# VectorE's order within a group of the second convolution: independent products moved between dependent pairs

## The diff under test

V2 and the difference t - d (`inv`) are put ahead of u; p8 (the second product into `pw`) goes behind `scaled`; the gate product into `big` goes between a0 and a; and the two halves of `mu` go one between a and ua, one behind ua. With that both halves of `mu` and the gate product stand ahead of `soft`; before, the halves stood behind it. The number of instructions and their shapes stay. V_OPS, the order in which the semaphore counts, follows.

```
-        V_OPS = ("m0", "u", "V2", "D", "p4", "V4", "p8", "V8", "p16", "x", "y", "nb", "b", "a0", "a", "ua", "gf",
-                 "mu_r", "mu_i", "hb", "h")
+        V_OPS = ("m0", "D", "V2", "u", "p4", "V4", "p8", "V8", "p16", "x", "y", "nb", "b", "a0", "gf", "a", "mu_r", "ua",
+                 "mu_i", "hb", "h")
...
                     stt(big, gl[m][:, 2], 0.1, gl[m][:, 1], ALU.mult, ALU.mult)
+                    dve.wait_ge(s["ahead_did"], ahead_did(st, "d"))
+                    tt(inv, t_, d_, ALU.subtract)
+                    squared("t2")
+                    stt(V2, d_, -2.0, quad, ALU.mult, ALU.add)
                     after("m0")
                     dve.wait_ge(s["ahead_did"], ahead_did(st, "bx_i"))
                     tt(u, big, u, ALU.mult)
-                    squared("t2")
-                    dve.wait_ge(s["ahead_did"], ahead_did(st, "d"))
-                    stt(V2, d_, -2.0, quad, ALU.mult, ALU.add)
-                    tt(inv, t_, d_, ALU.subtract)
                     after("V2")
                     tt(pw, t_, V2, ALU.mult)
...
                     stt(V4, d2, -2.0, quad, ALU.mult, ALU.add)
-                    after("V4")
-                    tt(pw, pw, V4, ALU.mult)
                 if st.on(-2):
...
                     V.tensor_tensor(scaled, psV[:, 0:G * P // 2], rstd_e, ALU.mult).then_inc(s["scaled"], 1)
                 if st.on():
+                    after("V4")
+                    tt(pw, pw, V4, ALU.mult)
                     squared("V4q")
...
                     stt(a0, t_, -1.0, beta, ALU.add, ALU.mult)
+                    tt(pair(big), pair(gl[m][:, 0]), both(beta), ALU.mult)
                     after("a0")
                     tt(pw, pw, a0, ALU.subtract)
+                    dve.wait_ge(s["own_did"], own_did(st, "p4"))
+                    tt(mu[:, :, re], m_[0], m_[1], ALU.subtract)
                     after("a")
                     tt(pair(ua), pair(u), both(pw), ALU.mult)
-                    tt(pair(big), pair(gl[m][:, 0]), both(beta), ALU.mult)
+                    tt(mu[:, :, im], m_[2], m_[3], ALU.add)
                 if st.on(1):
...
                 if st.on():
-                    dve.wait_ge(s["own_did"], own_did(st, "p4"))
-                    tt(mu[:, :, re], m_[0], m_[1], ALU.subtract)
-                    tt(mu[:, :, im], m_[2], m_[3], ALU.add)
                     after("mu_i")
                     tt(big, big, mu, ALU.mult)
```

More of the change, by code:

```diff
@@ L1587, in conv1 @@
                     tt(u, big, u, ALU.mult)
[L1588 to L1591, removed]
                     after("V2")
```

## The computation

```
def _L1_conv_ref(x_ri, ...):                       # x_ri: layer-normed x, 2 x 128 x 128 x 64
    forget_gate = sigmoid(x_ri @ Wf + bf + 2.0)
    input_gate  = sigmoid(x_ri @ Wi + bi)
    delta       = softplus(x_ri @ Wd + bd) * 0.1
    A, B = fft2 of padded 7x7 kernels, A scaled
    Bx   = B * x                                   # complex product
    inp  = delta * input_gate * Bx
    def step(h, _):
        return fg_r * (A h)_r + inp_r, fg_i * (A h)_i + inp_i
    h, _ = scan(step, 0, None, length=16)
    return concat([h_r, h_i])
x = x + _L1_conv_ref(_ln_c(x), ...)
```

## The kernel as it stood

| what | value |
|---|---|
| median of 3 runs | 1376.7 us |
| profiled execution: time, span | 1374.39 us, 1372.6 us |
| 900 to 1000 us: VectorE, GpSimd, ScalarE, TensorE busy | 93.73, 79.76, 74.55, 73.52 us |
| granted TensorE clock, 900 to 1000 us, 1000 to 1100 us | 0.72, 0.73 |
| eight gate products (L902) of one gate, quickest and slowest of those looked at | 1.16 us, 2.08 us |
| VectorE waiting for ScalarE's square (L1573 <- L1206), 900 to 1200 us | 4.3 us in 8 waits |
| TensorE waiting for `soft` (L897 <- L1632), 900 to 1200 us | 23.0 us in 17 waits |

### Profiler output for the unedited kernel

How to read it: one execution, slowest core, us unless ns; L and a number is a source line. 1 busy time by engine, 2 the same in 40 slices (tenths; PEclk the granted TensorE clock), 3 DMA queues, 4 the chain that set the end, 5 groups by cost and what they waited for, 6 DMA issues and landing times.

```text
span 1372.6 us, 24033 instructions
## 1 busy us (share of the span) xinstructions
PE 1047.8 (76%) x6287; PEld 793.6 (58%) x6287; DVE 1017.6 (74%) x1727; ACT 921.2 (67%) x1753; POOL 727.8 (53%) x833
## 2 busy tenths in 40 slices
PE   6999999988999999999857225777767677665433
PEld 4888888866777777777735213544444454443211
DVE  3776666653777776777554458999999999998972
ACT  4666666643788887888666746777677777776640
POOL 4333333322455555555331127788788778877601
PEclk9999999987999999999876657676686777777556
DMA  3222222222344443443364001222222222229100
GB/s 77 52 61 59 59 59 60 62 62 46 84 101 93 92 92 77 92 92 71 68 124 59 19 16 43 59 54 46 61 54 46 54 61 46 54 54 153 39 11 6
DMA packets 331203, 86.28 MB, mean 63 GB/s; under 512 B 326122, under 2 KB 330776, under 8 KB 331160
## 3 DMA queue, kind: packets, MB, share of 16 engines
q1 hardware_dynamic: 329928, 85.13, 29.1%
q0 software_dynamic: 512, 0.53, 0.2%
q10 hardware_dynamic: 720, 0.12, 0.0%
HBM read 60.30 MB, written 25.43 MB: 62 GB/s over the span
## 4 chain that ended last, share of the span: by engine, by line
PE 43%; ACT 18%; DVE 17%; issue 11%; POOL 6%; DMA 2%; SPq 1%; ACTq 1%; POOLq 0%; DVEq 0%
PE bank L739 9%; PE bank L718 8%; PE bank L902 5%; DVE bank L1570 5%; PE bank L685 3%; ACT L1074 3%; ACT L1073 3%; PE bank L728 3%; DVE zone L1573 3%; PE bank L704 3%; PE bank L695 2%; PE bank L649 2%; PE bank L715 2%; DVE bank L1573 2%; DVE zone L1570 2%
## 5 line engine op out<-in xcount | busy, mean ns | idle before, releaser
L518 POOL TENSOR_TENSOR zone<-zone 128x512 f32<-128x512 f32 x128 | 133.7, 1045 | 189.4 <-ACT zone L960 182.7
L511 POOL TENSOR_TENSOR zone<-zone 128x512 f32<-128x512 f32 x128 | 135.6, 1059 | 114.7 <-DVE zone L1365 70.7
L528 POOL TENSOR_TENSOR zone<-zone 128x512 f32<-128x512 f32 x64 | 81.2, 1269 | 186.0 <-DVE zone L1400 186.0
L902 PE MATMUL bank<-Wgblk,zone 128*128 128x128 f32 x768 | 174.6, 399 | 0.0
L902 PEld LDWEIGHTS bank<-Wgblk,zone 128*128 128x128 f32 x768 | 150.1, 291 | 35.8 <-issue 35.8
L718 PE MATMUL bank<-zone 64*128 64x128 f32 x1024 | 150.5, 288 | 0.0
L718 PEld LDWEIGHTS bank<-zone 64*128 64x128 f32 x1024 | 125.8, 190 | 37.8 <-issue 37.8
L649 PE MATMUL bank<-ident,zone 128*128 128x128 f32 x384 | 64.9, 296 | 98.8 <-POOL zone L518 47.8
L739 PE MATMUL bank<-zone 128*128 128x64 f32 x1024 | 131.8, 286 | 10.3 <-ACT zone L1013 10.3
L739 PEld LDWEIGHTS bank<-zone 128*128 128x128 f32 x1024 | 129.2, 205 | 11.3 <-ACT zone L1013 11.3
L1377 DVE TENSOR_REDUCE zone<-zone 128x8 f32<-128x512 f32 x128 | 86.9, 679 | 51.7 <-ACT zone L950 51.7
(11 more groups left out here) (220 smaller groups left out, 2602.1 us busy)
## 6 DMA issues: line engine op xcount, KB each, us to landing
zone<-in_x SPq DMA_DIRECT2D x192, 128.0 KB, 2.4
zone<-x_d SPq DMA_DIRECT2D x128, 128.0 KB, 2.3
head_d<-zone SPq DMA_DIRECT2D x64, 128.0 KB, 2.0
zone<-head_d SPq DMA_DIRECT2D x64, 128.0 KB, 2.5
x_d<-zone SPq DMA_DIRECT2D x64, 128.0 KB, 2.1
out<-zone SPq DMA_DIRECT2D x64, 128.0 KB, 2.1
zone<-in_L_ffn_weight SPq DMA_DIRECT2D x8, 512.0 KB
A<-in_L_ffn_weight SPq DMA_DIRECT2D x4, 512.0 KB
```

The source lines that it names most:

```text
L511: nc.gpsimd.tensor_tensor(flat(r.dst[m]), flat(r.src[m]), across(r.stats[m][:, 1, :]), ALU.subtract)\
L518: nc.gpsimd.tensor_tensor(flat(r.dst[m]), flat(r.dst[m]), across(r.stats[m][:, 4, :]), ALU.mult)\
L902: mm = nc.tensor.matmul(o[:, c], xT[m][:, c], Wgblk[:, w, :], start=False, stop=i == G - 1)
```

## On the chip

New time over old: 1.0087, so slower.

The changed kernel takes 1388.4 us (1384.85 to 1393.9), the kernel before, run beside it, 1375.93 us: ratio 1.0087, 95% interval 1.0044 to 1.013, so about 12 us slower. The profiled execution takes 1385.43 us, its span is 1383.6 us.

The account below looks back on a forecast made before the run. Pace set by the ring through three engines, or by VectorE's order where gate products are quick; an equal mix gives 15.5 against about 14.8 us, 0.7 us more for some 31 groups, 22 us: 1397 us, between 1372 and 1422.

Parts of the forecast that it names:

- the direction: Whole kernel: slower by over 1% given chance 0.68, within 1% 0.22, faster by over 1% 0.10.
- The ring: Second convolution, VectorE waiting through three engines: closed after 15.4 us; about a microsecond of slack with quicker gate products.
- the stretch from V8 to `soft`: Part of the ring on VectorE: to grow from 5.0 to about 6.6 us, less two broken pairs there.
- the price of the halves in their new place: Both halves of `mu`, moved ahead of `soft` into the ring's stretch from V8: 1.89 us together.
- Slow groups: Groups of the second convolution with slow gate products: about 17.0 us each after the change.
- middling group: Group of the second convolution with middling gate products: about 15.2 us after the change.
- the mix of groups: Granted clock 0.72 read as a mix of slow, middling, quick (about 14.2 us); equal one gives 15.5 against about 14.8 us.
- the broken pairs: VectorE's order: four dependent pairs broken up, about 0.1 us each, 0.4 us per group, 12 us over 32 groups if it paces.
- VectorE's own order: Second convolution: sets about 14.6 us a group where quicker gate products leave the ring slack.

## Review

### Why the prediction came out, and where its steps missed

**What was right: the direction and its cause.** The time rose by 12 us because both halves of `mu` went ahead of the instruction `soft`, which releases the bank for TensorE's gate products. Put back behind `soft`, with all the rest of the change kept, the kernel took 1366.99 us; with these halves alone moved in the kernel before it took 1390.63 us. The ring that the prediction named (`soft`, gate products, transposes, ScalarE's copy, square of V4, V8, `soft`) had had slack in 15 of 25 groups, where V8 did not wait for ScalarE's square; after the change V8 waited in all 25, 1.94 us in the mean in place of 0.21, and the stretch from V8 to `soft` had grown from 4.98 to 5.71 us. With ScalarE's squares put ahead of its copies, so that V8 no longer stood behind TensorE, that wait was gone and the changed order of VectorE took 1373.93 us; GpSimd's instructions then held over half of the critical chain from 900 to 1200 us and the gate products 2.0% of it, where they had held 35.9%. The direction came out, but not by as much as the prediction thought likeliest: it favoured a rise of more than 1%, and the ratio is 1.0087.

**Missed in size: the price of the halves in their new place.** The prediction took 1.89 us for the two, their price behind `soft`, and so a stretch of 6.6 us from V8 to `soft`. It grew to 5.71 us. The two halves lasted 1.14 us together in the mean, and 0.41 to 0.42 us each where GpSimd was idle beside them: how long such an instruction lasts depends on what GpSimd does at the place where it stands. Slow groups (gate products 7.6 us or more from first to last) therefore took 15.92 us in the mean and not 17.0. The six groups with gate products of 6.2 to 6.3 us took 14.3 us in the mean, from 13.9 to 15.2; the prediction had 15.2 us for a middling group.

**Missed the other way: the mix of groups.** The prediction took slow, middling and quick gate products in equal shares. They were slow in 15 of 25 groups, against 9 of 25 before, with the clock granted at 0.65 to 0.68 in place of 0.72 to 0.73, and in none of the 25 groups of either kernel were all three sets quick (none took less than 5.8 us). The two misses partly offset each other, and so it is luck that a mean group took 15.40 us against 15.5 forecast; as a mean group before was 14.98 us and not 14.8, the rise was 0.42 us and not 0.7, 13 us and not 22.

The clock by itself is not the cause. With the halves of `mu` put back it was as low (0.71, 0.67, 0.65), and yet the gate products took 6.86 us in the mean (7.23 in the changed kernel) and the kernel was 21 us quicker. With the halves alone moved it was 0.72, 0.71, 0.69, the gate products were slow in 8 of 25 groups, no more than before (7.14 us in the mean of all groups, against 6.80), and the kernel was as slow as the changed one. Why they were slow in more groups of the changed kernel no run settles. An estimate from the mean groups (slow ones 15.40 us before and 15.92 after, the others 14.74 and 14.61): six more slow groups in 25 are worth 0.16 to 0.31 us of the rise of 0.42 us.

**The saving was there, and was lost in the wait.** The prediction gave 12 us over 32 groups to the broken pairs (an independent instruction put between two of which the second waits for the first), but only where VectorE's order sets the pace. With V2 and the difference t - d ahead of u and p8 behind `scaled`, and nothing else, the kernel took 1366.59 us, 10 us less than before. In the changed kernel, VectorE arrived earlier at V8 and waited there for a square that TensorE held up. The other half of the change made this gain all but worthless: with both halves of `mu` ahead of `soft` the kernel took 1388.4 us with the early moves and 1390.63 us without them.

**The reason given for that saving was too narrow.** With these early moves alone, VectorE's stretch from `m0` to the sums (L1358), which holds `m0`, u, V2, the difference and p4, the first product into `pw`, fell by 0.57 us in the mean (2.98 to 2.41 us); a tenth of a microsecond for a broken pair does not give that. In groups where no instruction of the stretch was drawn out it fell only from about 2.43 to 2.20 us. The rest goes with GpSimd: in 7 of 26 groups of the kernel before, the difference ran beside GpSimd's scaling (L518). These groups took 15.1 to 15.8 us although V8 did not wait in them, so VectorE's own order was not always the 14.6 us that the prediction took for it. VectorE in such a group, before the change, and GpSimd's instructions beside it:

```profile
1053.90 0.41 DVE L1573 SCALAR_TENSOR_TENSOR zone<-zone,bank 128x256 f32<-128x256 f32 x1
1054.22 1.21 DVE L1570 TENSOR_TENSOR zone<-zone 128x256 f32<-128x256 f32 x1
1055.36 0.95 DVE L1570 TENSOR_TENSOR bank<-zone 128x256 f32<-128x256 f32 x1
...
1057.26 0.43 DVE L1570 TENSOR_TENSOR bank<-bank,zone 128x256 f32<-128x256 f32 x1
```

```profile
1054.11 1.04 POOL L518 TENSOR_TENSOR zone<-zone 128x512 f32<-128x512 f32 x1 [2.22 <-ACT zone L960]
1055.12 3.15 POOL L582 TENSOR_TENSOR zone<-A,zone 128x256 f32<-128x256 f32 x4
```

The difference lasted 1.21 us and p4 (at 1055.36) 0.95 us, both with two inputs in SBUF (zone) and both begun while a GpSimd instruction ran. The product at 1057.26, begun beside GpSimd too but with one input in a PSUM bank, took 0.43 us. Of VectorE's products of this size with two inputs in SBUF in the kernel before, 82 began while GpSimd was at work and 80 of these took over 0.5 us; of the other 46 none did. After the early moves the difference took 0.42 us in every group. The Trainium skill, page "SBUF — State Buffer", section "Who interferes with whom", says that a VectorE instruction with two SBUF inputs contends with a GpSimd instruction that reads SBUF, and that the order of issue decides which of the two is blocked; these rows and counts agree. How much of the 10 us is this and how much the broken pairs stays open: with the difference alone moved the kernel took 1371.71 us, with V2 alone 1370.76 us, and in both the difference had come clear of GpSimd.

### What to carry to other kernels

Before filling a gap on the busiest engine, look at who is waiting for the instruction that is pushed back: a release (here of a PSUM bank) belongs as early as its inputs allow, and independent work goes behind it. A busy share of 94% doesn't prove that an engine's own order sets the pace; add up the ring through the other engines, in its slow groups too, and a saving that ends in front of a wait of that ring is worth nothing.

### What the runs showed of the hardware

The same 128x256 instruction with two SBUF inputs on VectorE took from 0.41 to 1.32 us in the changed kernel, by what GpSimd was doing beside it: `mu`'s first half took 0.41 us with GpSimd idle and 1.32 us beside GpSimd's centring (1.04 us) of the same start. It can be held up by more than one: with the halves put back behind `soft`, one pair of them took 3.12 us while GpSimd ran four instructions without a gap. How a kernel's engines stand against each other sets such prices in many groups at once: moving V2 by itself freed the difference t - d behind it, which took at most 0.51 us then and 1.21 us in 7 of 26 groups before.
